# Logits with stationary tokens, a longer lead of the up products and half of the conv on GpSimd in a dense mixture of experts

### Which function is being tuned?

```python
def _L1_ffn_ref(x, w1, b1, w2, b2, centroids, w_route):
    x_norm = x / jnp.maximum(jnp.linalg.norm(x, axis=-1, keepdims=True), eps)
    c_norm = centroids / jnp.maximum(jnp.linalg.norm(centroids, axis=-1, keepdims=True), eps)
    logits = jnp.einsum('bsd,ed->bse', x_norm, c_norm) + jnp.einsum('bsd,ed->bse', x, w_route)
    gates = _top_k_softmax(logits, 2)          # 8 experts, the best 2 keep a gate
    h = jax.nn.gelu(jnp.einsum('bsd,edh->bseh', x, w1) + b1, approximate=False)
    expert_out = jnp.einsum('bseh,ehd->bsed', h, w2) + b2
    return jnp.einsum('bse,bsed->bsd', gates, expert_out)
...
# third layer, first step; x_pad holds 8 - 1 rows of zeros ahead of the tokens, and the
# 8 taps are the 8 rows of cond_1024
conv = conv_b + sum((x_pad[:, k:k + L, :] * conv_w[k, 0] for k in range(K)))
...
x = x + _L1_ffn_ref(_L1_cond_ref(x, cond_1024, ...), ...)
x = x + _L2_ffn_ref(_L2_cond_ref(x, cond_1024[:, None, :], ...), ...)
```

### What was edited?

The logits are made with the tokens stationary and the weights moving, so that they land with one token per partition; the copy and the transposes of the logits are gone. The lag between up and down products goes from two experts to three. Transposes of the pairs come at expert 3 of each tile, which by the lag lies between the last down product of one tile and the first of the next. Scores, choice and gates are made up to one tile sooner, those of tile 1 ahead of the first gated pass of tile 0. Input halves are made at experts 1 and 2. Taps 4 to 7 of tiles 0 to 6 go to GpSimd as a multiplication into a scratch tile and an addition; tile 7's stay on VectorE. A small buffer (w3sq) moves to make room for the scratch tile.

```diff
+POOL_TAP = 4
-        w3sq = WB[:, 4608:5120].rearrange("p (k m) -> p k m", k=KD)
+        w3sq = hidf[:, 1280:1792].rearrange("p (k m) -> p k m", k=KD)
+        tap_x = WB[:, 4608:5120]
...
+            def late_taps(j):                       # GpSimd
+                for tap in range(POOL_TAP, B):
+                    back = B - tap
+                    for k in range(KD):
+                        src = XT[:, k, cols(j, TILE - back)]
+                        dst = HT[:, k, bass.ds(j * TILE + back, TILE - back)]
+                        nc.gpsimd.tensor_scalar(tap_x[:, 0:TILE - back], src, condT[:, k, tap - 1:tap], None, ALU.mult).then_inc(tap_step, 1)
+                        n = (j * (B - POOL_TAP) + tap - POOL_TAP) * KD + k + 1
+                        pool.wait_ge(tap_step, n)
+                        pool.wait_ge(conv_step[k], j * B + tap)
+                        nc.gpsimd.tensor_tensor(dst, dst, tap_x[:, 0:TILE - back], ALU.add).then_inc(conv_step[k], 1)
+                        pool.wait_ge(conv_step[k], j * B + tap + 1)
+            for j in range(NTILE - 1):
+                pool.wait_ge(ffn[2]["out_done"], j + 1)
+                late_taps(j)
...
             square(0)                               # ScalarE
+            norm_sqrt(0)
             input_high(0)
-            logits_copy(0)
-            norm_sqrt(0)
             gate_exp(0)
             gates_copy(0)
             square(1)
+            norm_sqrt(1)
+            gate_exp(1)
             for f in range(RING):
                 mixture_hidden(f)
-            logits_copy(1)
-            mixture_high(0)
-            norm_sqrt(1)
-            mixture_high(1)
-            input_high(1)
-            mixture_high(2)
+            gates_copy(1)
...
+                    if c:
+                        mixture_high(c - 1)
                     if c >= RING:
-                        mixture_high(c - 1)
                         mixture_hidden(c)
+                    if f == 1 and j + 1 < NTILE:
+                        input_high(j + 1)
+                    if f == 2 and 0 < j < NTILE - 1:
+                        gates_copy(j + 1)
+                    if f == 3 and j:
+                        first_tap(j - 1)
+                    if f == 4 and j + 2 < NTILE:
+                        square(j + 2)
+                    if f == 6 and j + 2 < NTILE:
+                        norm_sqrt(j + 2)
+                    if f == 7 and j + 2 < NTILE:
+                        gate_exp(j + 2)
...
             sum_pair(1, 0)                          # VectorE
             add_turned(1, 0)
+            scores(0)
             sum_pair(1, 1)
+            choose2(0)
             input_low(0)
-            scores(0)
-            choose2(0)
             gates(0)
             add_turned(1, 1)
+            scores(1)
+            choose2(1)
+            gates(1)
...
                     gate_hidden(j * E + f)
+                    if f == 2 and j:
+                        mixture_out(j - 1)
+                    if f in (4, 5, 7) and j:
+                        conv_tap(j - 1, f - 3 if f < 6 else 3)
+                    mixture_low(j * E + f)
+                    if f == 1 and j + 2 < NTILE:
+                        sum_pair(1, j + 2)
+                    if f == 2 and j + 1 < NTILE:
+                        input_low(j + 1)
+                    if f == 3 and j + 2 < NTILE:
+                        add_turned(1, j + 2)
+                    if f == 5 and j + 2 < NTILE:
+                        scores(j + 2)
+                    if f == 6 and j + 2 < NTILE:
+                        choose2(j + 2)
+                    if f == 7 and j + 2 < NTILE:
+                        gates(j + 2)
...
             def logits2(j):                         # TensorE
                 pe.wait_ge(x_added, NTILE + j + 1)
-                for k in range(KD):
-                    nc.tensor.matmul(banks[7][0:RL], rw[:, 2, k], HT[:, k, cols(j)], start=k == 0, stop=False)
+                o = lambda s, a, b: banks[7][:, s * RL + a:s * RL + b]
+                for s in range(NSUB):
+                    for k in range(KD):
+                        nc.tensor.matmul(o(s, 0, RL - 1), HT[:, k, bass.ds(j * TILE + s * P, P)], rw[:, 2, k, 0:RL - 1],
+                                         start=s == 0 and k == 0, stop=False, skip_group_check=True)
                 pe.wait_ge(sq_ready, j + 1)
-                for k in range(KD):
-                    last = nc.tensor.matmul(banks[7][0:RL], rsq[:, k], sq[:, k], start=False, stop=k == KD - 1)
+                for s in range(NSUB):
+                    for k in range(KD):
+                        last = nc.tensor.matmul(o(s, RL - 1, RL), sq[:, k, s * P:(s + 1) * P], rsq[:, k, RL - 1:RL],
+                                                start=False, stop=k == KD - 1, skip_group_check=True)
...
             mixture_up(0)
-            turn_logits(0)
+            turn_pair(1, 1)
             mixture_up(1)
-            turn_pair(1, 1)
+            turn_gates(0)
             mixture_up(2)
+            logits2(1)
             mixture_up(3)
-            turn_gates(0)
-            logits2(1)
-            turn_logits(1)
             def gate_work(j, f):
-                if f == (0 if j else 3) and j + 2 < NTILE:
+                if f == (2 if j else 0) and j + 1 < NTILE:
+                    turn_gates(j + 1)
+                if f == 3 and j + 2 < NTILE:
                     turn_pair(1, j + 2)
-                if f == (3 if j else 5) and j + 2 < NTILE:
+                if f == 5 and j + 2 < NTILE:
                     logits2(j + 2)
-                if f == (4 if j else 6) and j + 1 < NTILE:
-                    turn_gates(j + 1)
-                if f == (5 if j else 7) and j + 2 < NTILE:
-                    turn_logits(j + 2)
-            MLAG = 2
+            MLAG = 3
```

More of the change, by code:

```diff
@@ L182, in build_program @@
         cent, cent_sq, route = (row_ops[0:E, i * D:(i + 1) * D] for i in (1, 2, 3))
-        gate_logitT = row_ops[:, 0:TILE]
         cent_n = sb("cent_n", [E, 4])
@@ L308, in build_program @@
         cent_psum = sem("cent_psum")
-        logit_psum, logitT_ready, logit_turned = sem("logit_psum"), sem("logitT_ready"), sem("logit_turned")
+        logit_psum, tap_step = sem("logit_psum"), sem("tap_step")
         sq_ready = sem("sq_ready")
@@ L995, in square @@
                 i.then_inc(sq_ready, 1)
[L997 to L1002, removed]
             def norm_sqrt(j):
@@ L1065, in _ @@
                     c = j * E + f
+                    if c:
+                        mixture_high(c - 1)
                     if c >= RING:
-                        mixture_high(c - 1)
                         mixture_hidden(c)
-                    if f == (2 if j else 5) and j + 1 < NTILE:
-                        gate_exp(j + 1)
-                    if f == (2 if j else 4) and j + 2 < NTILE:
-                        square(j + 2)
[L1073 to L1076, removed]
-                    if f == (4 if j else 6) and j + 1 < NTILE:
[L1078 to L1083, removed]
+                    if f == 1 and j + 1 < NTILE:
[5 more added lines that the diff above has]
+                    if f == 4 and j + 2 < NTILE:
+                        square(j + 2)
+                    if f == 6 and j + 2 < NTILE:
                         norm_sqrt(j + 2)
+                    if f == 7 and j + 2 < NTILE:
+                        gate_exp(j + 2)
             mixture_high(NTILE * E - 1)
@@ L1661, in scores @@
             def scores(j):
-                dve.wait_ge(logit_turned, j + 1)
-                V.tensor_copy(g_raw[:], banks[6][:, 0:NSUB * RL].rearrange("p (s n) -> p s n", n=RL)).then_inc(gate_step, 1)
+                dve.wait_ge(logit_psum, NBLK + NTILE + j + 1)
+                V.tensor_copy(g_raw[:], banks[7][:, 0:NSUB * RL].rearrange("p (s n) -> p s n", n=RL)).then_inc(gate_step, 1)
             def choose2(j):
@@ L1737, in mixture_tile @@
                     gate_hidden(j * E + f)
-                    if f == (0 if j else 3) and j + 2 < NTILE:
-                        add_turned(1, j + 2)
[L1740 to L1750, removed]
-                        choose2(j + 2)
[L1752 to L1762, removed]
-                    if f == (5 if j else 7) and j + 2 < NTILE:
-                        scores(j + 2)
+                    if f == 2 and j:
[8 more added lines that the diff above has]
+                    if f == 3 and j + 2 < NTILE:
+                        add_turned(1, j + 2)
+                    if f == 5 and j + 2 < NTILE:
+                        scores(j + 2)
+                    if f == 6 and j + 2 < NTILE:
+                        choose2(j + 2)
+                    if f == 7 and j + 2 < NTILE:
+                        gates(j + 2)
             dve.wait_ge(w2s_loaded, 11 * 16)
-            sum_pair(1, 2)
             for j in range(NTILE):
@@ L1770, in _ @@
             mixture_out(NTILE - 1)
-            conv_tap(NTILE - 2, 6)
-            conv_tap(NTILE - 2, 7)
```

(4 more changed lines are left out.)

### Where does the old version spend its time?

The page is one execution under the profiler, slowest core; times in us unless marked ns, Lnnn a source line. Parts: engine busy times, 40 slices in busy tenths (PEclk is TensorE's granted clock), DMA queues, the critical chain, the costliest instruction groups (busy, mean ns, idle before and its releaser), DMA issues.

```text
span 2709.1 us, 79576 instructions
## 1 busy us (share of the span) xinstructions
PE 2472.1 (91%) x29966; PEld 1915.5 (71%) x29967; DVE 1694.8 (63%) x8078; ACT 1130.8 (42%) x3461; POOL 416.3 (15%) x481
## 2 busy tenths in 40 slices
PE   7999999999999999987999999899896888999887
PEld 5777777777777777776999998455674333388476
DVE  4666666666666666665555555566664677852565
ACT  2223333333333333224666666112454655643555
POOL 1001000000000000001111111232452000000444
PEclk9999999999999999999999999899997999989989
DMA  9925545211122121304777776421455331100124
GB/s 308 348 93 189 183 162 197 73 64 62 58 73 73 57 68 51 116 11 163 259 248 255 255 256 201 176 84 45 128 152 174 118 109 63 64 0 0 33 80 140
DMA packets 179712, 351.32 MB, mean 130 GB/s; under 512 B 33960, under 2 KB 107280, under 8 KB 167632
## 3 DMA queue, kind: packets, MB, share of 16 engines
q1 hardware_dynamic: 160144, 296.56, 32.9%
q0 software_dynamic: 17344, 48.78, 5.0%
q10 hardware_dynamic: 1920, 1.84, 0.2%
HBM read 194.89 MB, written 152.24 MB: 128 GB/s over the span
## 4 chain that ended last, share of the span: by engine, by line
PE 73%; DVE 15%; ACT 5%; issue 4%; DMA 2%; POOL 1%; SPq 0%; POOLq 0%; DVEq 0%; ACTq 0%
PE bank L1977 19%; PE bank L2152 8%; PE bank L2163 8%; PE bank L1964 7%; PE bank L2259 4%; DVE rhpart L1354 3%; PE bank L2517 3%; ACT bank L865 2%; PE bank L2313 2%; PE bank L2268 2%; PE bank L2494 2%; PE bank L2327 2%; PE bank L2413 2%; DVE h_high L1369 2%; PE bank L2396 2%
## 5 line engine op out<-in xcount | busy, mean ns | idle before, releaser
L1977 PE MATMUL bank<-h_high,WB 128*128 128x8 f16 x9216 | 417.9, 169 | 31.1 <-DVE h_high L1369 23.8
L1977 PEld LDWEIGHTS bank<-h_high,WB 128*128 128x128 f16 x9216 | 341.1, 105 | 115.9 <-DVE h_high L1369 94.1
L1977 PE MATMUL bank<-rhpart,WB 128*128 128x8 f16 x6144 | 285.8, 171 | 76.8 <-DVE rhpart L1354 7.6
L1977 PEld LDWEIGHTS bank<-rhpart,WB 128*128 128x128 f16 x6144 | 241.8, 106 | 120.9 <-DVE rhpart L1354 120.1
L1977 PE MATMUL bank<-h_low,WB 128*128 128x8 f16 x4608 | 296.3, 170 | 0.0
L1964 PE MATMUL bank<-XT,WB 128*128 128x128 f32 x768 | 295.4, 482 | 0.0
L2152 PE MATMUL bank<-WA,WB 128*128 128x256 f16 x1872 | 256.9, 274 | 2.8 <-DMA b_up<-b_cols 2.8
L2163 PE MATMUL bank<-WB,hid 128*128 128x256 f16 x1872 | 254.9, 273 | 0.0
L865 ACT ACTIVATE bank<-bank 128x16 f32<-128x16 f32 x512 | 86.0, 168 | 402.0 <-PE bank L1977 402.0
L1471 DVE SCALAR_TENSOR_TENSOR hid<-WA,hid 128x256 f16<-128x256 f32 x312 | 131.8, 423 | 187.0 <-ACT hid L918 186.0
L1369 DVE TENSOR_TENSOR_SCAN h_high<-mix_times,bank 128x32 f16<-128x32 f32 x512 | 112.9, 221 | 199.8 <-ACT bank L871 199.8
(11 more groups left out here) (381 smaller groups left out, 4473.3 us busy)
## 6 DMA issues: line engine op xcount, KB each, us to landing
WB<-w_parts SPq DMA_DIRECT2D x80, 1024.0 KB, 5.2
tile_rows<-WA SPq DMA_DIRECT2D x32, 2176.0 KB, 12.7
WA<-tile_rows SPq DMA_DIRECT2D x78, 272.0 KB
WB<-in_L_ffn_w SPq DMA_DIRECT2D x36, 512.0 KB, 5.1
w_parts<-WB SPq DMA_DIRECT2D x36, 512.0 KB, 3.3
GB<-gates SPq DMA_DIRECT2D x7, 2048.0 KB
WA<-expert_rows SPq DMA_DIRECT2D x16, 512.0 KB
WB<-expert_rows SPq DMA_DIRECT2D x16, 512.0 KB
```

The costliest lines, as they stand in the source:

```text
L1977: last = nc.tensor.matmul(bank[:, m * width + s * B:m * width + (s + 1) * B], wpart[:, g, w, k, m * P:(m + 1) * P], part[a][:, k * B:(k + ...
```

### How long did it take before?

| what | value |
|---|---|
| median of 3 runs | 2711.03 us (2710.58 to 2714.5) |
| the profiled execution | 2710.83 us, span 2709.1 us |
| TensorE busy over the span, mean granted clock | 91%, 0.974 |
| first transposes of the mixture (L2209) on the chain | 2065.75 us |
| last down products (L2413), then the last update of XT (L1729) | 2338.87 us |
| 2220 to 2250 us: PE, DVE, ACT, POOL busy; granted clock | 27.82, 24.60, 18.88, 0.00 us; 1.00 |
| 2190 to 2220 us: the same | 26.59, 21.44, 17.86, 0.00 us; 0.89 |
| gated passes L1718, low halves L1722 (64 of each) | 44.0, 43.8 us |
| transposes of the logits L2375, 32 | 3.3 us |
| projections behind the mixture (L2474), 64 | 15.8 + 15.4 us |

### What happened to the run time?

The kernel now needs 3.7% more time.

The kernel became slower: 2811.35 us in the median against 2711.1 us, a ratio of 1.0368 with an interval of 1.035 to 1.0386, where 2673 us was forecast.

A forecast was written before the change was run, and what follows sets the result against it. TensorE, busy 26 to 28 of every 30 us in the second layer's mixture, sets the pace. Most of 24.7 us of waits, 16 us of logits and 3.3 us of transposes: 44 us, less some 6, gains 38: 2673 us, 8 in 10 between 2656 and 2692.

The forecast's parts named there:

- If every pass costs 1.28 us a tile takes GpSimd 20 us, which fits: Conv taps moved to GpSimd: two passes for each VectorE pass, at 1.28 us each 20 us a tile, which fits.
- the last tile's taps fit beside the 31 us of projections: End of the second layer's mixture: the last tile's taps fit beside the 31 us of projections behind it.
- The way to slower that was named: GpSimd's 20 us a tile stretch VectorE passes by three quarters; VectorE needs 36 us a tile, kernel about 2730 us; slower 0.04.
- turned round the logits are 128 products at 0.12 us, 16 us saved: Logits on TensorE: 64 products taking 31.7 us become 128 at 0.12 us, 15.5 us in all, saving 16 us.
- three products ready ahead, the transposes in the gap between two tiles and earlier gates take most of 24.7 us of waits away: TensorE's waits for XT's update 13.3 us, the input's low half 7.2, gates' rows 4.2: most of 24.7 us should go.
- I take off 6 us: Deduction of some 6 us: tile 1's gates precede tile 0's first product, and some waits only change their name.

### Why was the prediction wrong?

It forecast 2673 us, faster by 38 us, and the kernel took 2811.35 us against 2711.1 us before.

**The main cause is a ring of waits through GpSimd that the prediction did not see.** ScalarE's first tap of a tile waits on conv_step, the count on which the last taps of the tile before are counted. While those taps were VectorE's, ScalarE waited 6.3 us for them in all. On GpSimd they end late: ScalarE waited 108.3 us for them, and as it works in order, the mixture's next high half and GELU stood behind the first tap. VectorE's third tap, four experts further on in its list, then came 21.4 us later (2236.2 to 2257.6 us), GpSimd's taps 4 to 7 took 26.2 us more, and four of the seven steps from tile to tile took 45.7 to 47.7 us, where the kernel before has 27 to 35 us. With the taps of GpSimd counted on a semaphore of their own, and every pass left as it was, the kernel took 2746.63 us: the shared count cost 64.7 us. In the profiled executions the seven steps became 47.9 us shorter by it and the way behind the last tile's start 16.5 us. The kernel before with GpSimd's taps alone took 2769.98 us, 56.5 us above its before of 2713.46 us.

**The step: If every pass costs 1.28 us a tile takes GpSimd 20 us, which fits.** The prediction let this pass as harmless, and it is the step by which it missed the ring. It failed twice. The measured passes took 1.87 us (the multiplication by a column) and 1.35 us (the addition), 26 us a tile. And whether it fits was compared with the length of a tile, not with what waits for its end. The price was taken from the one addition that the trace had; for the multiplication, no row stood behind it. Once ScalarE does not wait for it, GpSimd's work still costs 13.8 us (2746.63 against 2732.82 us with all taps on VectorE).

**The step: the last tile's taps fit beside the 31 us of projections.** They did not. ScalarE's first tap of the last tile waited for GpSimd until 2446.1 us, VectorE's seven taps stood behind it, and TensorE's projections waited 13.0 us for them. From the start of the last tile to the end the changed kernel took 412.7 us against 389.3 us before, and 396.2 us with the separate count.

**The way to slower that was named, VectorE's passes stretched beside GpSimd's, is real and was not the main cause.** It was put at three quarters and 2730 us. In the kernel with the separate count the low-half pass took 936 ns against 688 ns with all taps on VectorE, a third more and not three quarters, single passes up to 1.75 us, while the update of XT, which reads one input from a bank, kept its 679 ns. The Trainium skill, page "SBUF — State Buffer", section "Who interferes with whom", says that a VectorE instruction with two SBUF inputs contends with a GpSimd instruction that reads SBUF; the passes on two SBUF tiles that stretched and the one that did not agree with it. In that kernel the stretch is larger than in the change itself (855 ns), and the time 64.7 us shorter. The stretch belongs to the 13.8 us, which also hold the longer way behind the last tile (396.2 against 388.1 us from tile 7 to the end in the profiled executions).

**The step: turned round the logits are 128 products at 0.12 us, 16 us saved.** This step failed by a slip of counting and by leaving the clock out. An f32 product stands as two records in the profile: the 24 rows from which 0.12 us was taken are 12 products in the code, and the 64 records before were 32. The new logits are 256 records: with all taps on VectorE they took 16.6 + 18.0 = 34.6 us against 31.7 us before. The Trainium skill, page "FP8 and Floating Point Precision", section "TensorE Precision Notes", counts four passes of the array for true FP32, which no row here separates; the two records are this trace's. Put into the kernel before alone, with the copy and the 3.3 us of transposes gone, the new logits took 36.3 us and made it 0.48% slower (2727.52 against 2712.28 us). There the granted clock fell to 0.50 behind a set, with TensorE recorded busy, and behind five of six sets the next six matmuls took 2.61 to 2.72 us, where in the kernel before they took 1.47 us behind all six.

**The step: three products ready ahead, the transposes in the gap between two tiles and earlier gates take most of 24.7 us of waits away.** For the lag this was right: a lag of three alone, with the update of XT one expert later, cut the wait for XT from 13.3 to 1.9 us and took the kernel to 2694.54 us, 0.68% faster. For the transposes it failed, and in the changed kernel the gain did not arrive. With the new order, all taps on VectorE, the three waits at tile starts and for the input still sum to 26.9 us: 17.1 for the sum of pairs, which VectorE now makes at expert 1 and which the transposes between two tiles wait for, 5.6 for XT, 4.2 for the input. Those for the sum and for XT sit next to each other, and the clock was at 0.5 in seven of eight tiles at the bias products behind them: 3.7 to 3.8 us each time, where six of eight took 1.98 us with the lag alone and four of eight in the kernel before. All bias products took 28.4 us against 20.7 us before.

**The step: I take off 6 us, for the first tile, which puts the second tile's gates ahead of its own first product, and for waits that change their name.** The first bias product came 11.6 us later than before. Making the gates of tile 1 later brought no measurable change (2732.01 us), so the reason given was at most a small part, no more than 1.8 us by the traces. Ahead of that product TensorE now makes the transposes of the pairs of the tile two ahead, and these waited 6.9 us for VectorE's sum; before, it waited 4.2 us for the gates' rows there and had no transposes ahead. What else holds it up was not isolated.

Together: of the 100 us, 65 are the shared count, 14 the rest of GpSimd's part, and some 19 the other parts; the last 2 us are the difference of two medians of the kernel before (2711.1 and 2713.46 us). In the 19 us the lag's gain (18 us when alone) is outweighed by the logits (15 us when alone) and, by difference, some 22 us of the new order. That last share is a remainder of single measurements that need not add up; which of its moves costs it was not tried one by one.

### What carries over to other kernels?

When work moves to a slower engine off the critical path, list every wait on the count that its end raises, and ask of each waiter what stands behind it in order; here independent columns shared a count, and splitting it gave back 65 us. Price a pass by a row of the same operation on that engine, and compare counts from the same unit, records with records. Small products and short waits can cost twice, as here, where TensorE's granted clock fell to 0.5 behind them: test a schedule's parts alone, as the two-line lag gained 0.68% while the package around it lost.

### What did the runs show of the hardware that was not expected?

- With the new logits alone TensorE's granted clock fell to 0.50 from 2252 to 2254 us, though it was recorded busy for 2.00 us of every 2 from 2242 us on. Ahead of the fall stood products with weight loads of 128 columns and 16 or 1 moving ones; the set of 512 moving columns at the same place in the kernel before left the clock at 1.00.
- GpSimd's one-input multiplication by a column (1.56 us at its shortest, 3.17 us at its longest, 508 to 511 columns) was slower than its two-input addition (1.09 to 2.03 us). The Trainium skill, page "GPSIMD Engine Reference", section "Engine selection", calls one-input work roughly line-rate and two-input work about two times slower than on VectorE. The addition agrees, with 1.35 us in the mean against 0.69 us for VectorE's multiplication of two tiles of 512 columns; the multiplication by a column, 1.87 us in the mean, does not, and the measurement decides here.
- VectorE and GpSimd stretched each other's passes: VectorE's low half 688 to 936 ns, GpSimd's multiplication 1.56 us at its shortest and 2.07 us in the mean.
